# Order of TensorE's waits ahead of the scores, and an earlier place for the router's places product

## What was changed

Before the scores, the same waits stand in another order: for `b == 2` the wait for `s_xt1c` comes first, then (all sequences but the first) `s_piece_c`, `s_vc`, `s_x1`, `s_turn`; for `b == 1` `s_logitTc` comes first. The places' product moves from just ahead of the swapped scores to just ahead of the maxima's swap, and loses its wait for the subtraction (`s_less`). VectorE reads the places directly behind the subtraction of the maxima, ahead of the transposition of the attention rows (`turn_att`).

```diff
                         pe.wait_ge(s_xt1c, 2)
-                    wait(pe, s_x1, i - 2)
-                    if i > 0:
-                        wait(pe, s_vc, i + 1)
-                        wait(pe, s_piece_c, min(4 + i, SEQS))
-                    wait(pe, s_turn, i - 1)
                     if b == 1 and core:
                         wait(pe, s_logitTc, g + 1)
+                    if b == 2 and nxt:
+                        wait(pe, s_xt1c, (g + 1) * 2 + 2)
+                    if i > 0:
+                        wait(pe, s_piece_c, min(4 + i, SEQS))
+                        wait(pe, s_vc, i + 1)
+                    wait(pe, s_x1, i - 2)
+                    wait(pe, s_turn, i - 1)
                     if i == 1:
                         pe.wait_ge(s_wo_wide, 1)
...
-                    if b in (1, 2) and nxt and i != 1:
-                        wait(pe, s_xt1c, (g + 1) * 2 + b)
+                    if b == 1 and nxt and i != 1:
+                        wait(pe, s_xt1c, (g + 1) * 2 + 1)
                     scores(i)
...
                         attend(i - 1, other_bank(i, 2))
+                    if b == 3 and prev2 and nxt:
+                        places(g - 2, other_bank(i, 3)[:, 2 * P:3 * P])
                     swap_max(i, other_bank(i, 3))
...
-                    if b == 3 and prev2 and nxt:
-                        wait(pe, s_less, i * 2 + 2)
-                        places(g - 2, other_bank(i, 3)[:, 2 * P:3 * P])
...
                     take_max_off(i, other_bank(i, 3))
+                    if b == 3 and prev2 and nxt:
+                        route_read_places(g - 2, other_bank(i, 3)[:, 2 * P:3 * P])
...
-                    if b == 3 and prev2 and nxt:
-                        route_read_places(g - 2, other_bank(i, 3)[:, 2 * P:3 * P])
                     if one:
                         divide_by_sums(i - 1)
```

## What the kernel has to compute

```python
x = x + xattn(layernorm(x), ctx, ctx)     # softmax(Q K^T / 4) V per head, then @ Wo + bo
h = layernorm(x)
probs = softmax(h @ router)               # 8 experts
weights, indices = top_k(probs, 2); weights = softmax(weights)
y_e = (silu(h @ gate[e]) * (h @ up[e])) @ down[e]
x = x + sum over the 2 chosen e of weight_e * y_e
```

## The kernel as it stood

| what | us |
|---|---|
| median of 3 runs | 1227.38 |
| lowest and highest run | 1226.47, 1228.01 |
| span of the profiled execution | 1228.1 |
| TensorE matmul busy | 1196.7 (97%) |
| VectorE busy | 652.1 (53%) |
| ScalarE busy | 546.2 (44%) |
| GpSimd busy | 425.4 (35%) |
| scores, L595, busy over the span | 73.8 |
| swapped scores, L609, busy over the span | 75.1 |

### Profiler output for the unedited kernel

The page is one execution under the profiler, slowest core; times in us unless marked ns, Lnnn a source line. Parts: engine busy times, 40 slices in busy tenths (PEclk is TensorE's granted clock), DMA queues, the critical chain, the costliest instruction groups (busy, mean ns, idle before and its releaser), DMA issues.

```text
span 1228.1 us, 30335 instructions
## 1 busy us (share of the span) xinstructions
PE 1196.7 (97%) x10994; PEld 976.9 (80%) x10995; DVE 652.1 (53%) x1814; ACT 546.2 (44%) x896; POOL 425.4 (35%) x356
## 2 busy tenths in 40 slices
PE   8999999999999999899999999999999999999996
PEld 6667667766777676788888888888888888888995
DVE  3678888888888889744552222222222222222332
ACT  4566666666666665645322222222222222223442
POOL 3211444443434433236455433333332222222332
PEclk9999999999999999999999999999999999999998
DMA  5544565565655443435444433333333333333432
GB/s 157 155 139 139 174 174 174 173 174 174 174 174 174 140 139 106 107 57 96 74 79 79 69 52 52 51 50 51 51 52 51 49 51 51 52 52 40 57 49 30
DMA packets 176432, 121.07 MB, mean 99 GB/s; under 512 B 103840, under 2 KB 159392, under 8 KB 176320
## 3 DMA queue, kind: packets, MB, share of 16 engines
q1 hardware_dynamic: 148832, 81.41, 27.3%
q0 software_dynamic: 26400, 37.09, 17.5%
q10 hardware_dynamic: 1088, 1.05, 0.3%
HBM read 57.24 MB, written 45.46 MB: 84 GB/s over the span
## 4 chain that ended last, share of the span: by engine, by line
PE 92%; DVE 3%; DMA 2%; issue 1%; ACT 0%; SPq 0%; POOL 0%; POOLq 0%; DVEq 0%
PE banks L566 74%; PE banks L595 5%; PE banks L609 5%; PE banks L620 4%; DMA heads<-qT 2%; DVE row_max L1090 1%; PE banks L601 1%; PE banks L572 1%; PE banks L649 1%; DMA out<-x_sb,token 1%; SPq L309 0%; PE banks L749 0%; DVE att_rows L1103 0%; ACT qT L910 0%; PE banks L655 0%
## 5 line engine op out<-in xcount | busy, mean ns | idle before, releaser
L513 POOL DMA_INDIRECT out<-x_sb,token x135 | 210.7, 1561 | 415.0 <-DVE x_sb L1441 351.2
L928 ACT ACTIVATE qT<-banks 128x1024 f32<-128x1024 f32 (+1 forms) x75 | 70.4, 938 | 462.4 <-PE banks L566 434.9
L1435 DVE TENSOR_TENSOR heads<-qT,banks 128x1024 f32<-128x1024 f32 (+1 forms) x75 | 83.6, 1115 | 340.3 <-PE banks L566 337.7
L566 PE MATMUL banks<-down_sb,heads 128*128 x1080 | 245.5, 379 | 0.9 <-DVE heads L1435 0.9
L566 PE MATMUL banks<-xnT,kT 128*128 128x256 f32 (+1 forms) x1216 | 242.8, 357 | 0.6 <-DVE xnT L1320 0.6
L566 PE MATMUL banks<-xnT,probs 128*128 128x256 f32 (+1 forms) x1184 | 238.4, 359 | 0.0
L566 PEld LDWEIGHTS banks<-xnT,kT 128*128 128x128 f32 x1216 | 212.1, 190 | 25.9 <-issue 0.7
L566 PEld LDWEIGHTS banks<-xnT,probs 128*128 128x128 f32 x1184 | 208.4, 190 | 25.1
L566 PEld LDWEIGHTS banks<-down_sb,heads 128*128 128x128 f32 x1080 | 204.0, 190 | 28.2 <-issue 1.1
L462 POOL DMA_INDIRECT sorted_x<-xn,slots_now x128 | 125.3, 979 | 247.3 <-PE banks L620 81.3
L1090 DVE TENSOR_REDUCE row_max<-banks 128x16 f32<-128x2048 f32 x64 | 146.6, 2290 | 30.9 <-PE banks L595 30.4
(11 more groups left out here) (187 smaller groups left out, 1238.7 us busy)
## 6 DMA issues: line engine op xcount, KB each, us to landing
xn<-sorted_x SPq DMA_DIRECT2D x240, 64.0 KB
x_sb<-in_x SPq DMA_DIRECT2D x16, 512.0 KB, 4.1
ctxT_sb<-in_ctx SPq DMA_DIRECT2D x16, 512.0 KB
heads<-kT SPq DMA_DIRECT2D x128, 64.0 KB
heads<-qT SPq DMA_DIRECT2D x128, 64.0 KB
xT_sb<-in_xT SPq DMA_DIRECT2D x16, 512.0 KB, 5.4
out<-x SPq DMA_DIRECT2D x16, 512.0 KB
gate_sb<-_L_ffn_kernel_gating_EDF SPq DMA_DIRECT2D x8, 512.0 KB
```

Source lines behind the costliest of these rows:

```text
L513: pool.indirect_dma_start(out=out[:, :], out_offset=bass.IndirectOffsetOnAxis(ap=token[:, v, h:h + 1], axis=0), in_=ys[:, 2 * u + h, :], i ...
L566: last = nc.tensor.matmul(dst, lhsT, rhs, start=(i == 0), stop=(i == len(pairs) - 1))
L928: nc.scalar.activation(gatedT[:, 0:w * F], all_banks[:, 1024 * place:1024 * place + w * F], ACT.Silu).then_inc(s_silu, 1)
L1435: nc.vector.tensor_tensor(fusedT[:, u, 0:w * F], gatedT[:, 0:w * F], gate_up[:, 1024:1024 + w * F], ALU.mult).then_inc(s_fuse, 1)
```

## On the chip

Change in run time: -0.36%.

| | before | after |
|---|---|---|
| median, us | 1227.91 (6 runs) | 1224.48 (6 runs) |
| lowest and highest, us | 1226.47, 1229.64 | 1222.62, 1226.06 |
| ratio | | 0.9964, 95% interval 0.9953 to 0.9975 |
| profiled span, us | 1228.1 | 1221.9 |
| last scores start, us | 504.84 | 499.07 |

The account below looks back on a forecast made before the run. The prediction took TensorE to set the time in the kernel's first part, sequence by sequence. Its terms summed to 1227.4 - 3.0 - 1.3 = 1223.1 us; it predicted 1223.2 us, range 1218.5 to 1228.5.

Parts of the forecast that it names:

- The main step: Ahead of a group's third sequence's scores: the late wait, put first, gives back about 0.2 us in 15 groups, 3.0 us.
- The wait for ScalarE's copy: Ahead of the third sequence's scores: putting the wait for the swapped activations' copy first saves 3.0 us over 15 groups.
- The forecast's reading: At the scores' weight load: a signal is answered sooner if the load carries the wait than if separate with others behind.
- The places: Ahead of a group's first sequence: transposition becomes the last signal, about 0.1 us sooner in 13 groups, 1.3 us.
- The strongest way to slower: Before scores: load carries another wait, transposition ends late; 0.2 us lost in 15 groups, 0.05 in 13, 1231 us; slower 0.09.

## Looking back

### Why the prediction was right, and where its steps were not

The main cause of the gain is the order in which TensorE's waits stand ahead of the scores. With the order alone changed, the kernel was 6.3 us faster (ratio 0.9949, 0.9933 to 0.9964). With the places' product and its read alone moved, the ratio was 1.0000 (0.9987 to 1.0013). The whole change measured 1224.48 us, 4.4 us faster (ratio 0.9964, 0.9953 to 0.9975); repeated in other rounds it measured 0.9944 (0.9926 to 0.9963). The forecast was 1223.2 us (its sum gave 1223.1). The main step held, that the late wait put first gives time back at every pass. But it was mis-sized, 3.0 us where that wait alone brought 4.7 and the whole order 6.3, and the 1.3 us for the places did not come. The two errors offset each other, so it is partly luck that the forecast came within 1.3 us.

**The wait for ScalarE's copy.** The forecast gave 0.2 us in 15 groups, 3.0 us, for putting this wait first. The direction and the way in were right (1.20 to 1.00 us). Mis-sized was the term: the scores then also end sooner, and the step from them to the projection falls from 1.10 to 1.01 us. With this wait alone moved to the front, a group was 0.34 us shorter and the kernel 4.7 us faster (2.5 to 6.8).

**Why it helps.** The forecast's reading was that a signal is answered sooner if the weight load itself carries the wait than if the wait is a separate instruction with others behind it. The comparison held, but it joined two causes, and carrying is the small one. With the same wait second in the program, in the last wait-only instruction ahead of the load, the load still started 0.06 to 0.07 us after the copy's end, against 0.05 us when it was first and 0.32 us before. What counts is how many separate waits stand behind the late one, each of which TensorE works through although it is long satisfied. In the trace of before five stood behind the copy's wait: (0.32 - 0.07) / 5 = 0.05 us each. Ahead of the fourth sequence, two stood behind the wait for the queries' copy, and 0.07 + 2 x 0.05 = 0.17 us is what the trace shows. The trace's records of these instructions say the same: from the one with the copy's wait on, there are three with two waits each, and each starts 0.105 us after the one before it. That the load carries the late wait is worth only 0.04 to 0.05 us more, on the way out. The Trainium skill, page "Perfetto Trace Analysis", section "Per-engine timelines", has a sequencer-only instruction wait in the sequencer itself, which takes up the next instruction only afterwards, while a TensorE instruction waits in a queue and lets the sequencer go on. By that, waits behind a late separate one are handled one after another once it is through, as the trace's 0.17 and 0.32 us agree with. Its page "Advanced Engine Details and Errata", section "Network/Comms", gives 50 to 100 ns for reading a semaphore from a sequencer; the 0.05 us per wait measured here is at the lower end; that it is the same act was not shown.

**A gain that the forecast left out.** The same reordering moves the wait for the queries' copy to the front for the fourth sequence of each group. The load comes 0.08 us after that copy instead of 0.17, and the step out of these scores falls from 1.10 to 1.00 us. That is the 0.12 us in a group (0.46 against 0.34) between the full order and the copy's wait alone.

**The places.** The forecast gave 0.1 us in 13 groups, 1.3 us, because the last signal ahead of a group's first scores would be the transposition's and come sooner. These scores do start 1.22 us after the swapped ones instead of 1.35, but two parts of the step failed. The last signal is not the transposition's, at 0.8 us after the start of the swapped scores, but the landing of the query heads' DMA, at 1.06 to 1.13 us, a wait that the forecast did not count. And the projection behind waits for the first exponentials: from the swapped scores to its load it is 2.46 us after and 2.45 before, so nothing is won there. The forecast also had the places' product cost TensorE the same at either place. It does not: from the attention product to the swapped scores it takes 2.26 us instead of 2.41, and this is what a steady group wins, 0.13 to 0.17 us in eight of the 13 groups, 1.1 us in all. One more group loses 0.1 us, because the query heads come too late, and in three groups the wait for them is longer still and differs from trace to trace. More than that is given back at sequence 60, where VectorE is the slower engine. There VectorE comes to the row maxima 0.28 us later, because the places' product stands ahead of the maxima's swap and the places' read ahead of the transposition. TensorE waits 0.56 us instead of 0.28 and then 1.47 us, and its granted clock falls (0.79 over an 8 us stretch, 1.00 before); the next swapped scores take 2.09 us instead of 1.17, and the step from the scores of 60 to those of 61 is 9.34 to 9.37 us instead of 7.79. This is so in all three traces with the places moved everywhere and in none of the others. With the places of only that last group put back the step was 7.79 us again. So outside the three groups with the long waits 1.1 us are won and 1.7 lost, which agrees with the ratio of 1.0000, whose interval is 1.6 us to either side.

**The strongest way to slower** was that the load carries another wait than the first and the late one gets more waits behind it. In the trace the load carries the first wait, and it starts 0.05 us after the copy's end, which rules that out.

**What stays open.** The steady groups of the whole change (0.58 us less each) are worth more than the 4.4 us measured. One part is the 1.6 us at sequence 60. Another is that in the traces of the changed kernel a wait of 2 us for the DMA of the query heads is followed by a lower clock (from sequence 19 to 21 in one trace, 2.4 us more than before; from 35 to 37, 2.0 us more, in the trace of its repetition and in that of the kernel with the last places put back). The traces of before, of the waits alone and of the two with the copy's wait alone have waits for the same DMA too, the longest of 1.1 to 1.4 us, without a fall of the clock there. With the places alone moved the longest was 0.9 us. Whether the faster TensorE brings the longer waits on or it is chance was not tried. Nor do the times settle whether the whole change is better than the waits alone: 0.9964 and, repeated, 0.9944 against 0.9949.

### What to carry to other kernels

Where one instruction has many waits, find in the trace which signal comes last and put its wait where no separate wait stands behind it; here each one behind it cost 0.05 us at every pass, and a late load cost a second time on the way out. A weight load that starts some 0.1 us ahead of its matmul is the sign that nothing is lost; idle time of 0.2 to 0.3 us on the loads put down to "issue" can be the sign that something is, though a load that waited for a DMA showed it too (0.20 us at sequence 40 after the change). When work is put ahead of a signal to another engine, look at the places where that other engine is the slower one: what is harmless in a steady group came back there as 0.28 us more waiting, and the clock fell behind it. And count the waits inside the function that is called, not only those listed ahead of it: here the one for the query heads' DMA ended last.

### What the runs showed of the hardware that was not expected

- TensorE's waits that no weight load carries stand in the trace as instructions of their own with up to two waits each, one every 0.105 us when all are satisfied.
- A wait in the last separate instruction ahead of a weight load lets the load start 0.06 to 0.07 us after ScalarE's copy ends, nearly as soon as a wait carried by the load (0.05 us).
- 0.28 us more idle time of TensorE went with a fall of its clock: after waits of 0.28 and 1.47 us the matmuls kept 2.4 GHz (swapped scores 1.17 us), after 0.56 and 1.47 us the swapped scores took 2.09 us, in three traces of three; five traces show the first case.
- In one trace of the changed kernel, after a wait of 2.14 us for a DMA, the scores still took 1.17 us and only the projection behind them was slow (1.76 us instead of 1.16): the clock fell after the work had resumed. In two other traces, after waits of 1.98 and 2.06 us for the same DMA, the scores themselves were slow (1.32 and 2.09 us).
